# A first unit loaded, projected and evicted in four pieces instead of two halves

### What does this kernel compute?

```python
y = einsum('oc,bchw->bohw', w_ptg, x) + b_ptg      # 64 -> 48 channels, x is 4 x 64 x 504 x 504 fp32
y = pad(y, to multiples of 16 at the 1/8 scale)    # then pixel_unshuffle by 8 and by 4
# each block: 16 tokens; q, k, g of 16 * 64 numbers each
sa = softmax(einsum('bik,bjk->bij', q, k), axis=2)
o  = einsum('bij,bjc->bic', sa, g)
o  = pixel_shuffle(pixel_shuffle(o, 4), 8)[:, :, :504, :504]
return einsum('oc,bchw->bohw', w_out, o) + b_out + x
```

### Which lines change?

The first unit's two halves are cut into two pieces each, of two pixel columns. In memory a piece is contiguous, with rows of 4 KB for each of the 128 partitions (a half had rows of 8 KB). The weights are issued behind the first piece instead of behind the first half. The first unit has twelve projections of 256 columns in place of six of 512, each evicted for itself, over six PSUM banks; the last six wait for the bank. The output of the unit is in the same order of pieces, put back on the host, and is still stored by halves. Counts of evictions that later units wait for move up by six. Nothing else changes.

```diff
--- before.py
+++ after.py
@@ -85,11 +85,21 @@
 
         PROJECTIONS = [(0, Q), (0, K), (0, G), (1, Q), (1, G), (1, K)]
         PARTS = len(PROJECTIONS)
+
+
+        PIECES = 2
+        PIECECOLS = PARTCOLS // PIECES
+        FIRST_PROJECTIONS = [(0, 0, Q), (0, 0, K), (0, 0, G), (0, 1, Q), (0, 1, K), (0, 1, G),
+                             (1, 0, Q), (1, 0, G), (1, 0, K), (1, 1, Q), (1, 1, G), (1, 1, K)]
         SCORE_BANK, PT_BANK, MIX_BANK, PROJ_BANK, OUT_BANK, WARM_BANK = 0, 1, 0, 2, 4, 3
 
         def proj_bank(u, j):
 
-            return PROJ_BANK + (j if u == 0 else j % 2)
+            return PROJ_BANK + j % (PARTS if u == 0 else 2)
+
+        def parts_before(u):
+
+            return PARTS * (u + 1) if u else 0
 
         def out_bank(u, h):
 
@@ -97,6 +107,7 @@
 
         x_loaded = [[sem(f"x_loaded_{s}_{h}") for h in range(HALVES)] for s in range(SLOTS)]
         out_stored = [[sem(f"out_stored_{s}_{h}") for h in range(HALVES)] for s in range(SLOTS)]
+        piece_loaded = [sem(f"piece_loaded_{h}") for h in range(HALVES)]
         w_loaded = sem("w_loaded")
         rest_loaded = sem("rest_loaded")
         zero_made = sem("zero_made")
@@ -156,6 +167,15 @@
         def slot_part(u, h):
             return X[:, u % SLOTS, h * part_size(u):(h + 1) * part_size(u)]
 
+        def piece(h, k):
+            size = part_size(0) // PIECES
+            return slot_part(0, h)[:, k * size:(k + 1) * size]
+
+        def dram_piece(t, h, k):
+            size = 128 * part_size(0) // PIECES
+            first = (PIECES * h + k) * size
+            return t[first:first + size].rearrange("(p f) -> p f", p=128)
+
         def slot_rows(u, h, r, count):
             return slot_part(u, h)[:, r * row_size(u):(r + count) * row_size(u)]
 
@@ -170,9 +190,11 @@
             first = slice(0, at["bias"].stop)
             rest = slice(at["bias"].stop, params.shape[1])
 
-            load(0, 0)
+            sp.dma_start(piece(0, 0), dram_piece(x, 0, 0)).then_inc(piece_loaded[0], 16)
             sp.dma_start(par[:, first], params[:, first]).then_inc(w_loaded, 16)
-            load(0, 1)
+            sp.dma_start(piece(0, 1), dram_piece(x, 0, 1)).then_inc(x_loaded[0][0], 16)
+            sp.dma_start(piece(1, 0), dram_piece(x, 1, 0)).then_inc(piece_loaded[1], 16)
+            sp.dma_start(piece(1, 1), dram_piece(x, 1, 1)).then_inc(x_loaded[0][1], 16)
             sp.dma_start(par[:, rest], params[:, rest]).then_inc(rest_loaded, 16)
             for u in range(1, SLOTS):
                 for h in range(HALVES):
@@ -223,15 +245,29 @@
             act.wait_ge(zero_made, 1)
             nc.scalar.activation(E[:, 0, 0:1], zero[:, 0:1], ACT.Exp)
 
+            def keep_first():
+
+                end = wide[0] - 1
+                for j, (h, k, kind) in enumerate(FIRST_PROJECTIONS):
+                    act.wait_ge(projected, j + 1)
+                    made = PS[:, proj_bank(0, j), 0:PIECECOLS * ntoks[0]].rearrange(
+                        "p (c t s) -> p c t s", c=PIECECOLS, s=SIDE)
+                    col = PARTCOLS * h + PIECECOLS * k
+                    kept = QKG[:, kind, 0, col:col + PIECECOLS, :].rearrange("p c (t s) -> p c t s", s=SIDE)
+                    nc.scalar.activation(kept[:, :, 0:end, :], made[:, :, 0:end, :], ACT.Identity,
+                                         bias=bias[:, kind:kind + 1])
+                    nc.scalar.activation(kept[:, :, end, :], made[:, :, end, :], ACT.Identity,
+                                         bias=bias[:, END_BIAS + kind:END_BIAS + kind + 1]).then_inc(qkg_kept, 1)
+
             def keep(u, first, last):
                 g = u % GROUPS
                 for j in range(first, last):
                     h, kind = PROJECTIONS[j]
-                    act.wait_ge(projected, PARTS * u + j + 1)
+                    act.wait_ge(projected, parts_before(u) + j + 1)
                     made = PS[:, proj_bank(u, j), 0:row_size(u)].rearrange("p (c t s) -> p c t s", c=PARTCOLS, s=tall[u])
                     kept = QKG[:, kind, g, PARTCOLS * h:PARTCOLS * (h + 1), :].rearrange(
                         "p c (t s) -> p c t s", s=SIDE)[:, :, 0:wide[u], 0:tall[u]]
-                    if u in (0, LAST):
+                    if u == LAST:
 
                         end = wide[u] - 1
                         nc.scalar.activation(kept[:, :, 0:end, :], made[:, :, 0:end, :], ACT.Identity,
@@ -259,7 +295,7 @@
                 act.dma_start(dram_part(out, u, h), slot_part(u, h)).then_inc(out_stored[u % SLOTS][h], 16)
 
             act.wait_ge(w_loaded, 16)
-            keep(0, 0, PARTS)
+            keep_first()
             exponential(0)
             act.wait_ge(pads_made, KINDS)
             keep(1, 0, 3)
@@ -309,7 +345,10 @@
                                         inverse[:, g:g + 1], None, ALU.mult).then_inc(normed, 1)
 
             def turn_g(u):
-                dve.wait_ge(qkg_kept, PARTS * u + PROJECTIONS.index((HALVES - 1, G)) + 1)
+                if u:
+                    dve.wait_ge(qkg_kept, parts_before(u) + PROJECTIONS.index((HALVES - 1, G)) + 1)
+                else:
+                    dve.wait_ge(qkg_kept, FIRST_PROJECTIONS.index((HALVES - 1, PIECES - 1, G)) + 1)
                 if u == LAST:
                     dve.wait_ge(pads_made, 2 * KINDS)
                 g = u % GROUPS
@@ -365,21 +404,31 @@
             keep_warm(START_WARM_UPS)
             pe.wait_ge(w_loaded, 16)
 
+            def project_first():
+                for j, (h, k, kind) in enumerate(FIRST_PROJECTIONS):
+                    if kind == Q:
+                        pe.wait_ge(x_loaded[0][h] if k else piece_loaded[h], 16)
+                    if j >= PARTS:
+                        pe.wait_ge(qkg_kept, j - PARTS + 1)
+                    size = PIECECOLS * ntoks[0]
+                    for r in range(ROWS):
+                        mm = nc.tensor.matmul(PS[quarter(r), proj_bank(0, j), 0:size], W[:, kind, :],
+                                              piece(h, k)[:, r * size:(r + 1) * size], start=True, stop=True)
+                    mm.then_inc(projected, 1)
+
             def project(u, first, last):
                 for j in range(first, last):
                     h, kind = PROJECTIONS[j]
                     if kind == Q:
                         pe.wait_ge(x_loaded[u % SLOTS][h], times(u))
-                    if u:
-
-                        pe.wait_ge(qkg_kept, PARTS * u + j - 1)
+                    pe.wait_ge(qkg_kept, parts_before(u) + j - 1)
                     for r in range(ROWS):
                         mm = nc.tensor.matmul(PS[quarter(r), proj_bank(u, j), 0:row_size(u)], W[:, kind, :],
                                               slot_rows(u, h, r, 1), start=True, stop=True)
                     mm.then_inc(projected, 1)
 
             def score(u):
-                pe.wait_ge(qkg_kept, PARTS * (u + 1))
+                pe.wait_ge(qkg_kept, parts_before(u + 1))
                 if u == LAST:
                     pe.wait_ge(pads_made, 2 * KINDS)
                 if u:
@@ -424,7 +473,9 @@
                 for q in range(TILES):
                     size = tile_size(u, q)
                     mixes = OF[quarter(q), g, :, PARTCOLS * h:PARTCOLS * (h + 1), :]
-                    if tall[u] == SIDE:
+                    if u == 0:
+                        mixes = mixes.rearrange("p r (k c) t -> p k r (c t)", k=PIECES)
+                    elif tall[u] == SIDE:
                         mixes = mixes[:, :, :, 0:size]
                     else:
                         mixes = mixes.rearrange("p r c (t s) -> p r (c t) s", s=SIDE)[:, :, :, 0:tall[u]]
@@ -432,7 +483,7 @@
                                           mixes, start=True, stop=True)
                 mm.then_inc(out_made, 1)
 
-            project(0, 0, PARTS)
+            project_first()
             score(0)
             pe.wait_ge(ident_made, 1)
             pe.wait_ge(rest_loaded, 16)
@@ -523,6 +574,20 @@
     return pixels.transpose(5, 0, 2, 3, 6, 4, 1)
 
 
+def by_pieces(pixels):
+
+    halves, ch, sub, rows, cols, columns, sides = pixels.shape
+    pixels = pixels.reshape(halves, ch * sub, rows, 2, cols // 2, columns * sides)
+    return np.ascontiguousarray(pixels.transpose(0, 1, 3, 2, 4, 5))
+
+
+def from_pieces(made, shape):
+
+    halves, ch, sub, rows, cols, columns, sides = shape
+    made = made.reshape(halves, ch * sub, 2, rows, cols // 2, columns * sides)
+    return made.transpose(0, 1, 3, 2, 4, 5).reshape(shape)
+
+
 def build_program(size, units, c1, param_width):
     fp32 = mybir.dt.float32
     nc = bass.Bass("TRN2", target_bir_lowering=False)
@@ -551,7 +616,9 @@
     in_maps = []
     for core in range(NCORES):
         image, part = divmod(core, parts)
-        pixels = [pixels_of(padded[image], unit).reshape(-1) for unit in units[part]]
+        pixels = [pixels_of(padded[image], unit) for unit in units[part]]
+        pixels[0] = by_pieces(pixels[0]).swapaxes(1, 2)
```

(4 more changed lines are left out.)

### What did one profiled run look like?

The page is one execution under the profiler, slowest core; times in us unless marked ns, Lnnn a source line. Parts: engine busy times, 40 slices in busy tenths (PEclk is TensorE's granted clock), DMA queues, the critical chain, the costliest instruction groups (busy, mean ns, idle before and its releaser), DMA issues.

```text
span 205.9 us, 5342 instructions; the slowest of 8 cores (202.1 to 205.9 us)
## 1 busy us (share of the span) xinstructions
PE 176.7 (86%) x2085; PEld 57.1 (28%) x2087; DVE 137.6 (67%) x240; ACT 77.4 (38%) x158; POOL 4.0 (2%) x19
## 2 busy tenths in 40 slices
PE   6497979999999999999999999999999698968200
PEld 2123232424242423232332324232324123332000
DVE  0004328878797979697878878887777558886910
ACT  2065535343535353534443534344353225410000
POOL 4000000000000000000000000000002000000000
PEclk9999999999999999999999999999999889999855
DMA  5999999999999999999999999999999999999981
GB/s 153 251 312 313 342 332 348 332 383 336 317 325 313 331 313 304 322 342 320 328 315 328 326 310 335 317 323 326 296 330 323 338 400 356 354 352 345 377 326 47
DMA packets 9527, 65.59 MB, mean 319 GB/s; under 512 B 1184, under 2 KB 1312, under 8 KB 5408
## 3 DMA queue, kind: packets, MB, share of 16 engines
q1 hardware_dynamic: 4896, 32.69, 55.5%
q10 hardware_dynamic: 4608, 32.57, 40.1%
HBM read 32.69 MB, written 32.57 MB: 317 GB/s over the span
## 4 chain that ended last, share of the span: by engine, by line
PE 40%; DMA 31%; DVE 16%; issue 4%; ACT 2%; DVEq 1%; ACTq 0%; SPq 0%
PE PS L377 24%; DMA out<-X 15%; DMA X<-x 13%; DVE X L333 12%; PE PS L431 6%; PE PS L410 5%; DMA par<-params 3%; DVE OF L321 3%; PE PS L391 3%; ACT QKG L237 2%; PE PS L397 1%; DVE GT L316 1%; DVEq L48 0%; ACT QKG L239 0%; ACT QKG L242 0%
## 5 line engine op out<-in xcount | busy, mean ns | idle before, releaser
L377 PE MATMUL PS<-X,par 128*32 128x512 f32 (+2 forms) x768 | 96.7, 607 | 5.0 <-DMA par<-params 2.7
L333 DVE SCALAR_TENSOR_TENSOR X<-PS,par,X 128x512 f32<-128x512 f32 (+2 forms) x128 | 84.3, 723 | 0.4 <-PE PS L431 0.4
L242 ACT ACTIVATE QKG<-PS,par 128x496 f32<-128x496 f32 (+1 forms) x84 | 57.1, 680 | 69.8 <-PE PS L377 66.3
L431 PE MATMUL PS<-OF,par 32*128 32x512 f32 (+2 forms) x256 | 36.9, 625 | 6.3 <-DVE X L333 5.3
L316 DVE STREAM_TRANSPOSE GT<-QKG 128x1024 f32<-128x1024 f32 x16 | 19.9, 1245 | 32.9 <-ACT QKG L239 16.6
L377 PEld LDWEIGHTS PS<-X,par 128*32 128x32 f32 x768 | 19.3, 111 | 58.7 <-issue 56.8
L321 DVE STREAM_TRANSPOSE OF<-PS 128x1024 f32<-128x1024 f32 x16 | 20.0, 1249 | 5.6 <-PE PS L410 5.5
L410 PE MATMUL PS<-GT,PT 32*32 32x256 f32 x512 | 21.8, 394 | 0.1
L391 PE MATMUL PS<-QKG 128*64 128x64 f32 x512 | 18.9, 225 | 3.0 <-issue 1.4
L391 PEld LDWEIGHTS PS<-QKG 128*64 128x64 f32 x512 | 16.6, 138 | 16.2 <-issue 16.2
L431 PEld LDWEIGHTS PS<-OF,par 32*128 32x128 f32 x256 | 10.7, 183 | 15.9 <-issue 15.8
(11 more groups left out here) (19 smaller groups left out, 16.9 us busy)
## 6 DMA issues: line engine op xcount, KB each, us to landing
X<-x SPq DMA_DIRECT2D x16, 1024.0 KB, 24.5
out<-X ACTq DMA_DIRECT2D x16, 1024.0 KB, 24.2
X<-x SPq DMA_DIRECT2D x14, 992.0 KB, 25.3
out<-X ACTq DMA_DIRECT2D x14, 992.0 KB, 27.1
X<-x SPq DMA_DIRECT2D x2, 768.0 KB, 23.7
out<-X ACTq DMA_DIRECT2D x2, 768.0 KB, 9.2
par<-params SPq DMA_DIRECT2D x1, 64.0 KB, 9.7
par<-params SPq DMA_DIRECT2D x1, 51.5 KB, 6.3
```

What stands on the lines that cost most here:

```text
L242: nc.scalar.activation(kept, made, ACT.Identity, bias=bias[:, kind:kind + 1]).then_inc(qkg_kept, 1)
L333: nc.vector.scalar_tensor_tensor(out=place, in0=made, scalar=bias[:, OUT_BIAS:OUT_BIAS + 1], in1=place, op0=ALU.add, op1=ALU.add).then_inc ...
L377: mm = nc.tensor.matmul(PS[quarter(r), proj_bank(u, j), 0:row_size(u)], W[:, kind, :], slot_rows(u, h, r, 1), start=True, stop=True)
L431: mm = nc.tensor.matmul(PS[:, out_bank(u, h) + q, 0:ROWS * PARTCOLS * size], WO[quarter(q), :], mixes, start=True, stop=True)
```

### How long did it take before?

| | |
|---|---|
| time, median of 2 runs | 206.85 us (206.77 to 206.93) |
| time of the profiled execution | 207.48 us |
| its span (slowest core, core 2) | 205.9 us |
| spans of the 8 cores | 202.1 to 205.9 us |
| busy PE, DVE, ACT | 176.7, 137.6, 77.4 us |
| moved by DMA | 65.59 MB, mean 319 GB/s |

### What was predicted before the run?

The prediction took the DMA engines as the bound: -2 us at the start, +2 us in TensorE's wait for the last loads, 0 to +0.3 us for 4 KB rows, up to -0.5 us let through; 206.6 us, range 205.0 to 208.3.

### Did it help?

Run time went up by 2.0%.

The changed kernel takes 210.93 us (median of 11 runs) against 206.76 us (median of 10) for the kernel before. The ratio is 1.0195, with a 95% interval of 1.0161 to 1.0229. It is slower, by 1.6 to 2.3%, and the time lies above the predicted range. The ratios in this document are formed from the fast executions alone, so that they are not exactly the quotients of the medians beside them. The profiled execution took 210.22 us, with a span of 208.7 us on its slowest core, core 5; the spans of the eight cores are 204.6 to 208.7 us.

What follows compares the result with a forecast made beforehand.

Steps and rivals of the forecast that it cites:

- The start: First unit: score products start at 14 to 15 us instead of 16.87, some 2 us earlier; entered as -2 us.
- Twelve smaller evictions: First unit, ScalarE: some 0.6 us each against 0.86, 7 us in all against 5.2, but starting 3 us sooner.
- the gain does not reach the end: Whole run: DMA engines are busy nine tenths or more, so stores 2 us earlier take bandwidth from the loads.
- The size of that term: Last loads: perhaps up to 2 us later, TensorE's wait growing by what it had gained; entered as +2 us.
- The backlog at the end: Last stores: 9.2 us to land behind a backlog; this or other cores might let up to -0.5 us through.
- the load of the last unit: End chain: a 25.87 us load, taken as the last unit's, for which TensorE waits 2.0 us.
- The rows of 4 KB: First 2 MB of loads: the shorter rows cost 0 to +0.3 us.
- The other side: End: last unit's loads 2 us later, all passed on by the final chain, 209 us; over 2% slower, chance 0.04.
- the lower transfer rate: Slowest core: a lower transfer rate in the slower case would give 211.2 us.

### Why was the prediction wrong?

**The main cause.** The change makes the kernel slower because its stores start too early. The first store's data start at 37.1 us instead of 41.9 us. From then on loads and stores share the DMA engines evenly, about 160 GB/s each from 60 to 160 us, where the loads alone had had some 330. So the loads fall behind by about 1 MB by 60 us (14.56 MB loaded against 15.61), which at 160 GB/s is 6.6 us, and the last load's data come at 175.8 us instead of 169.4. The work behind the last load then takes about 31 us, and during it the DMA engines stand partly idle: 208.7 us of span on the slowest core against 205.9. It was shown by holding the first store back by 5 us in the otherwise unedited changed kernel: 1.0037 times the time before (1.0011 to 1.0062) instead of 1.0162 to 1.0195. The three ratios come from three sets of runs, each against the kernel before beside it.

**The start: right.** The prediction had the score products start some 2 us earlier. They start 2.2 us earlier in the median of the cores (16.95 to 14.7 us). Twelve smaller evictions were no obstacle: those that waited for no pixels ran every 0.5 us, where the prediction had allowed 0.6.

**That the gain does not reach the end: right.** The prediction said that stores started earlier take bandwidth from the loads, and that the DMA engines are the limit. The DMA engines busy in nearly every slice and the equal bytes of both directions in the middle of the run agree with it. The Trainium skill, "DMA: Bandwidth & Descriptors", section "Queues, rings and completion order", says that a DMA engine takes turns between the queues that have work, a packet at a time; the trace agrees, with 2242 packets of loads and 2238 of stores between 60 and 160 us.

**The size of that term: this is the step that failed.** The prediction put the delay of the last load at up to 2 us and cancelled it against the 2 us gained at the start. The last load's data came 6.3 us later in the mean of the cores, and TensorE's waits for loads grew from 2.0 to 6.9 us in the mean of the cores, and from 2.0 to 9.6 us on the slowest one, not by the 2 us of the forecast. There were two reasons.

- It counted only the earlier computation. The issue of the first store took 3.16 to 3.95 us in the kernel before and 0.38 us after, so the store's data came 4.8 us earlier, not 2. This was in the timeline before: a DMA issue of 3.95 us at 35.76 us where the later ones take 0.34. The long issue is a matter of where an 8 KB packet of an instruction queue falls. It came at 34.6 to 38.1 us before, within that issue on every core, and at 24.6 to 25.8 us in the changed kernel, whose ScalarE stream has more instructions ahead of the store. Eighteen idle activations in the kernel before moved the packet to 23.9 to 27.6 us and cut the issue to 0.38 us on all cores. That ScalarE waited for these instructions is inferred from this; no record names the wait. The Trainium skill, "Runtime: NRT & Kernel Launch", section "Instruction fetch mechanics", calls the cost of such a fetch mostly hidden; if the wait is read rightly, some 3 us of it were not hidden here, while this kernel's loads kept the DMA engines full.
- The delay of the last load was larger than the 4.8 us by which the store's data came earlier. Worked out from the rates, half of 330 GB/s lost for 4.8 us is 0.8 MB, and at 160 GB/s these take 5 us more: one microsecond for one, as the prediction had it. Measured were 1.05 MB and 6.3 us. Of these, 0.12 MB were missing at 20 us already, before any store (5.01 MB of pixels against 5.13); in the second profile of the changed kernel, from other runs, they were not missing (5.13 MB), and its last load's data came at 173.9 us. What else adds to the 0.8 MB was not isolated.

**The backlog at the end: seen, but its size not used.** The prediction read from the 9.2 us that the last stores took to land that they stood behind a backlog. Such a backlog is also slack for a late load, and it was finite: in the mean of the cores the time behind the last load's data fell from 33.8 to 30.8 us, which gave back 3.0 us of the 6.3, and the other 3.3 us went into the spans. That is our account of why the parts look harmless alone. The kernel before with only the shorter issue took 1.0019 times its time (0.9985 to 1.0053). The changed kernel with its first store issued 3 us later, which leaves the earlier computation and all later stores where they were, took 1.0054 times (1.0013 to 1.0095). Both together took 1.0162 to 1.0195.

**A reading that was wrong.** The prediction took the load that TensorE waits 2.0 us for, which lands at 161.65 us, for the load of the last unit. It is the second half of the last unit but one; the two loads of the last unit land at 166.9 and 171.6 us, and on the slowest core TensorE waits for them in neither kernel. The load of the chain is 7.0 us later after the change (168.65 us), like the last load, so the forecast does not hang on this.

**The rows of 4 KB.** The prediction allowed 0 to 0.3 us. The four pieces loaded in 4 KB rows, with six whole projections behind them, took 1.0030 times the time before (0.9988 to 1.0072), and the bytes loaded by 20 us were no fewer (5.19 MB, against 5.20 with the old loads on the same chip). No cost was found. With twelve projections as well, and the first store held back, 5.11 MB were loaded by then on that chip. At 160 GB/s the missing 0.08 MB are worth 0.5 us, an estimate, which would fit the 0.1 to 0.6% that remain of the loss with the first store held back by 5 us. It was not tested.

**The other side.** The prediction named the right way to a slower kernel, the last loads landing later with the final chain passing it on, at 209 us, and gave slower by over 2% a chance of 0.04. The measured ratio of 1.0195 is at that border (1.0161 to 1.0229). A look at the work behind the last load would have raised that chance. No row or run shows the lower transfer rate that it priced at 211.2 us. On one core of the kernel before the stores start at 39.7 us, its last load's data come at 171.8 us, and its span exceeds that by 31.1 us with the last stores landing in 3.9: that core already had next to no slack left.

**What stays open.** With the first unit's two stores issued some 10 us later the last load's data come at 163.0 us, 10.9 us earlier than in the changed kernel, yet the time is 1.0117 times that before (1.0072 to 1.0163). On the slowest core a backlog of stores ends it then; the mean core is 1.5 us slower than in the kernel before beside it, and the spread between the cores is a microsecond larger. Why was not settled. Of the starts tried, those with the first store's data between 39.0 and 42.3 us took at most 1.0054 times the time before, and those at about 37 and at 47.6 us cost 1.2 to 2.0%. Whether there is a best place within that stretch the runs do not resolve.

### What carries over to other kernels?

Where loads and stores both keep the DMA engines full, starting the stores earlier is not free: it delays the last load. Here that was 6.3 us for a first store 4.8 us earlier and 10.9 us for one 10.9 us earlier, though only about 1 us for one 2.9 us earlier. The time behind the last load is the part that nothing hides. Before speeding up the head of such a kernel, compare the time behind the last load with what the computation and the stores behind it need alone; the difference is all that the loads may lose. If the head is made faster all the same, keep the first store where it was: in this kernel that took back about four fifths of the loss.

### What did the runs show of the hardware that I had not expected?

A DMA issue of 0.38 us took 3.16 to 3.95 us when an 8 KB packet of an instruction queue fell within it, under full load of the DMA engines. Eighteen instructions added far ahead of it removed this.

In the shared stretch the queue of the loads took 61.4% of the engines' time and that of the stores 38.2%, for 15.93 and 16.02 MB: a packet of a load took longer than one of a store, and yet the two queues moved nearly the same number of packets (2242 and 2238).
